# Graph attention layer: splitting the output weights on ScalarE and VectorE instead of GpSimd

**Trace summary.** The page is one execution under the profiler, slowest core; times in us unless marked ns, Lnnn a source line. Parts: engine busy times, 40 slices in busy tenths (PEclk is TensorE's granted clock), DMA queues, the critical chain, the costliest instruction groups (busy, mean ns, idle before and its releaser), DMA issues.

```text
span 2644.1 us, 85939 instructions
## 1 busy us (share of the span) xinstructions
PE 2591.2 (98%) x36620; PEld 2222.1 (84%) x36620; DVE 2344.5 (89%) x3432; ACT 2082.1 (79%) x1999; POOL 144.8 (5%) x150
## 2 busy tenths in 40 slices
PE   7999997999999999999999999999999999999998
PEld 3555555999999999999999999999999999944443
DVE  6777767999999999999999999999999998766666
ACT  5556567999999999999999999999999999622222
POOL 2441004000000000000000000000000000000000
PEclk9999998999999999999999999999999999999999
DMA  7876762121111112111111111121111111455554
GB/s 234 225 201 178 186 155 74 33 45 32 37 40 37 33 37 45 32 37 34 44 33 37 42 35 34 35 45 33 37 37 41 33 32 37 115 144 154 155 148 130
DMA packets 319517, 204.58 MB, mean 77 GB/s; under 512 B 280848, under 2 KB 281360, under 8 KB 315280
## 3 DMA queue, kind: packets, MB, share of 16 engines
q1 hardware_dynamic: 298512, 127.21, 20.5%
q0 software_dynamic: 7040, 41.95, 7.3%
q10 hardware_dynamic: 13824, 33.56, 3.3%
HBM read 164.13 MB, written 55.31 MB: 83 GB/s over the span
## 4 chain that ended last, share of the span: by engine, by line
PE 76%; issue 15%; DMA 4%; POOL 2%; DVE 2%; ACT 1%; ACTq 0%; POOLq 0%; SPq 0%
PE ps L992 70%; DMA adj_in<-in_adj 4%; PE ps L911 2%; PE ps L913 2%; PE ps L912 2%; DMA seq_d<-seq_o 1%; ACT adj_in L452 1%; PE ps L901 0%; POOL rstd L433 0%; PE ps L929 0%; DVE prod L616 0%; ACT seq_o L469 0%; POOL rhs L417 0%; POOL vbuf L410 0%; POOL adj_odd L357 0%
## 5 line engine op out<-in xcount | busy, mean ns | idle before, releaser
L521 ACT ACTIVATE state<-s1row,s 128x1024 int8<-128x1024 f32 x1536 | 1617.4, 1137 | 45.2 <-PE ps L992 44.9
L992 PE MATMUL ps<-rhs,state 128*128 128x130 f16 x16384 | 1220.9, 220 | 16.8 <-DVE neg L729 12.7
L992 PE MATMUL ps<-rhs,neg 128*128 128x130 f16 x16384 | 1222.2, 220 | 0.0
L992 PEld LDWEIGHTS ps<-rhs,state 128*128 128x128 fp8e4 x16384 | 1004.6, 97 | 17.4 <-issue 17.2
L992 PEld LDWEIGHTS ps<-rhs,neg 128*128 128x128 fp8e4 x16384 | 1004.4, 97 | 0.0
L721 DVE SCALAR_TENSOR_TENSOR state<-state,adjT 128x1024 uint32<-128x1024 uint32 x512 | 627.1, 1225 | 20.7 <-ACT state L521 13.2
L710 DVE TENSOR_SCALAR state<-s1row,s 128x1024 uint8<-128x1024 f32 x512 | 385.0, 752 | 0.3 <-DVE rhs L683 0.3
L729 DVE TENSOR_SCALAR neg<-state 128x2048 uint16<-128x2048 uint16 x512 | 352.8, 689 | 9.0 <-DVE state L721 0.5
L911 PE MATMUL ps<-w_hi,xT_hi 128*128 128x512 f16 x496 | 189.1, 381 | 16.4 <-DVE xT_lo L606 16.3
L546 ACT ACTIVATE ev<-ps 128x1040 f32<-128x1040 f32 x128 | 132.9, 1038 | 85.9 <-PE ps L992 85.9
L912 PE MATMUL ps<-o_w,hT_hi 128*128 128x512 f16 x512 | 194.0, 379 | 0.0
(11 more groups left out here) (102 smaller groups left out, 1770.3 us busy)
## 6 DMA issues: line engine op xcount, KB each, us to landing
s1row<-s_d SPq DMA_DIRECT2D x63, 512.0 KB, 4.3
xin<-in_x SPq DMA_DIRECT2D x32, 512.0 KB, 5.1
adj_in<-in_adj POOLq DMA_DIRECT2D x16, 1024.0 KB, 14.3
adj_odd<-in_adj POOLq DMA_DIRECT2D x16, 1024.0 KB, 9.8
seq_d<-seq_o ACTq DMA_DIRECT2D x64, 256.0 KB, 4.7
hid_d<-vbuf SPq DMA_DIRECT2D x128, 128.0 KB, 2.6
xres<-in_x SPq DMA_DIRECT2D x32, 512.0 KB, 5.1
out<-ybuf ACTq DMA_DIRECT2D x32, 512.0 KB, 5.0
```

What stands on the lines that cost most here:

```text
L521: nc.scalar.activation(state[:, slot, jj, :].bitcast(I8), s1row[:, slot_row, :], ACT.Sign, scale=-1.0, bias=ns2[:, head, j:j + 1]).then_in ...
L992: return nc.tensor.matmul(ps[:, k, br * V2:(br + 1) * V2], m[:, sl, jj, k * P:(k + 1) * P].bitcast(F8), rhs[:, par, j, br, :], start=start ...
```

**Old kernel.**

| what | value |
|---|---|
| measured time, median of 3 (lowest to highest) | 2649.26 us (2648.19 to 2652.07) |
| the profiled execution: its own time; span of its trace | 2646.28 us; 2644.1 us |
| busy over the span: PE, VectorE, ACT, GpSimd | 2591.2, 2344.5, 2082.1, 144.8 us |
| mean granted TensorE clock | 0.994 |
| start of `fix_adj` (L593) for the pairs 2 to 7 | 86.43, 110.77, 135.46, 160.56, 186.18, 212.54 us |
| TensorE's wait for `xT_lo` in the first stage | 16.3 us, 7 times, longest 5.6 us |
| GpSimd's split of the weights, three instructions, x8 | 2844, 1051, 2166 ns each (mean) |
| VectorE's L616 on 128x512 where GpSimd is idle; beside the split | 0.69 us; 1.11, 1.67, 2.39 us |

**Task.**

```python
# N = 4096 nodes, D_IN = 1024, H = 16 heads of DH = 64
seq = (x @ W_seq).reshape(N, H, DH)
score1 = jnp.einsum('nhd,d->hn', seq, a1)
score2 = jnp.einsum('nhd,d->hn', seq, a2)
scores = leaky_relu(score1[:, :, None] + score2[:, None, :], 0.2)
scores = scores + (1.0 - adj)[None, :, :] * -65500.0
attn = softmax(scores, axis=-1)
hidden = jnp.einsum('hij,jhd->ihd', attn, seq).reshape(N, D_IN)
hidden = elu(hidden @ W_out + b_out)
out = layernorm(x + hidden, axis=-1)
```

**Patch.** GpSimd no longer computes the split; it keeps the reads and the stores. At the end of each even tile t from 2 to 16, ACT writes the high part (scaled by 256) and VectorE the low part in one instruction. GpSimd waits for VectorE (`wo_split`) before it stores the parts, and again before the next read; ACT waits for the read and for the stores of the split before.

```diff
--- before.py
+++ after.py
@@ -170,6 +170,8 @@
 
         s1T = state[:, 2, :, :].rearrange("p b c -> p (b c)")[:, 0:4 * 4 * P].bitcast(F32)\
             .rearrange("p (k c) -> p k c", k=4)
+        wo_hi, wo_lo = (part.rearrange("p i (a c) -> p i a c", a=2) for part in wo_part)
+        wo_whole = wo_raw.rearrange("p (i a) c -> p i a c", a=2)
         ph13.close()
 
         ph4 = ExitStack()
@@ -205,7 +207,7 @@
             s1_stored col_stored s1rep_written first_step first_made cmp_act cmp_dve
             pos_made neg_made neg_used rhs_step rhs_made v_step bank_ready bank_free
             mix_step den_step hout_made hid_stored stage_loaded
-            wo_read wo_step wo_stored wo_loaded b_loaded half_made o_written
+            wo_read wo_hi_made wo_split wo_stored wo_loaded b_loaded half_made o_written
             z_made e_in_made e_made y_made y2_made bn_made mv_made rstd_made nmr_made yn_made
             """.split()
         s = type("Sems", (), {n: sem(n) for n in names})
@@ -367,20 +369,12 @@
             pool.dma_start(adj_in[:, 1, :], adj_t[1, 0, :, :]).then_inc(adj_loaded[1], DMA)
 
             for k in range(KT):
+                if k:
+                    pool.wait_ge(s.wo_split, k)
                 pool.dma_start(wo_raw, w_out[k * P:(k + 1) * P, :].rearrange("p (a c) -> p a c", a=4))\
                     .then_inc(s.wo_read, DMA)
                 load_adj(k)
-                pool.wait_ge(s.wo_read, (k + 1) * DMA)
-                nc.gpsimd.tensor_scalar(wo_raw, wo_raw, W_SCALE, None, ALU.mult).then_inc(s.wo_step, 1)
-                pool.wait_ge(s.wo_step, 3 * k + 1)
-                if k:
-                    pool.wait_ge(s.wo_stored, 2 * k * DMA)
-                hi, lo = (w.rearrange("p i (a c) -> p i a c", a=2) for w in wo_part)
-                whole = wo_raw.rearrange("p (i a) c -> p i a c", a=2)
-                nc.gpsimd.tensor_copy(hi, whole).then_inc(s.wo_step, 1)
-                pool.wait_ge(s.wo_step, 3 * k + 2)
-                nc.gpsimd.tensor_tensor(lo, whole, hi, ALU.subtract).then_inc(s.wo_step, 1)
-                pool.wait_ge(s.wo_step, 3 * k + 3)
+                pool.wait_ge(s.wo_split, k + 1)
                 for i, part in enumerate(wo_part):
                     pool.dma_start(wo_d[i, k, :, :].rearrange("p (a c) -> p a c", a=2), part)\
                         .then_inc(s.wo_stored, DMA)
@@ -488,6 +482,12 @@
                 if t == 1:
                     degrees(0, 0)
                     degrees(0, 1)
+                if t % 2 == 0 and 2 <= t < 2 + 2 * KT:
+                    k = t // 2 - 1
+                    act.wait_ge(s.wo_read, (k + 1) * DMA)
+                    if k:
+                        act.wait_ge(s.wo_stored, 2 * k * DMA)
+                    nc.scalar.activation(wo_hi, wo_whole, ACT.Copy, scale=W_SCALE).then_inc(s.wo_hi_made, 1)
                 for n in end:
                     adj_copy(n // 4, n % 4)
 
@@ -632,6 +632,11 @@
                 if 0 < t < NT - 1:
                     x_low(t + 1, (t + 1) % 2)
                 scores(t, 1)
+                if t % 2 == 0 and 2 <= t < 2 + 2 * KT:
+                    k = t // 2 - 1
+                    dve.wait_ge(s.wo_hi_made, k + 1)
+                    nc.vector.scalar_tensor_tensor(out=wo_lo, in0=wo_whole, scalar=W_SCALE, in1=wo_hi,
+                                                   op0=ALU.mult, op1=ALU.subtract).then_inc(s.wo_split, 1)
 
             x_low(0, 0)
             for k in range(KT):
```

**After the run.** The edit cost 0.75% of the run time.

| | kernel before | changed kernel |
|---|---|---|
| measured time, median of 4 (lowest to highest) | 2649.24 us (2648.19 to 2652.07) | 2669.99 us (2666.17 to 2672.67) |
| ratio to before, 95% interval | | 1.0075 (1.006 to 1.0089) |
| span of the profiled execution | 2644.1 us | 2666.5 us |
| busy: ACT, VectorE, GpSimd | 2082.1, 2344.5, 144.8 us | 2091.5, 2340.2, 95.2 us |
| start of `fix_adj`, pairs 1 to 8 | 62.08, 86.43, 110.77, 135.46, 160.56, 186.18, 212.54, 238.89 | 63.03, 89.48, 117.37, 147.57, 175.34, 205.40, 232.57, 261.94 |

The change is slower by 20.7 us. By the starts of `fix_adj`, the first stage ends 21.8 us later (434.66 - 412.89), about all of the 22.4 us by which the spans differ. The seven spacings between pairs 1 and 8 took 176.8 us before and take 198.9 us now: 25.3 and 28.4 us each.

The account below looks back on a forecast made before the run. It took a ring of even rows' landing, sums, copy and issues as the bound, 24.8 us becoming 28.5 to 29.5. Seven pairs add 24 to 30 us, with the last stores' delay about +28: 2677 us, range 2660 to 2694.

Parts of the forecast that it names:

- The direction: Whole kernel: slower, given a chance of 0.92, against 0.04 for faster and 0.04 for within 0.2%.
- the ring: First stage: even rows' landing, sums, copy and next issues bound each pair, 24.8 us before, 28.5 to 29.5 us after.
- The sum: First stage: 24 to 30 us over seven pairs, with the last stores' delay about +28 us.
- The later issue of the even rows: GpSimd's queue: even adjacency rows issued near 115.4 us instead of 112.76, 2.7 us later.
- VectorE's split (about 1.2 us): End of an even tile: the split adds about 1.2 us after the second half's scores, ending near 111.4 us.
- the transfers' issues: GpSimd, before the adjacency rows: two stores, 1.24 us to the next issue, then the weight read, 0.95 us.
- 1 MB of weights ahead on the queue: Even rows' landing: weights stand ahead of them on the same queue instead of behind, 1 to 2 us more.
- the last stores: After the seven pairs: their delay is added to 24 to 30 us, making the sum about +28 us.
- The strongest way to the other side: First stage: faster landing hides later loads and VectorE's relief counts, about 2642 us; faster was given 0.04.
- VectorE's relief: VectorE instructions beside GpSimd's split: no longer stretched, 0.4 to 1.7 us in each of eight pairs.

**Why the prediction was right.**

The prediction was 2677 us, in a range of 2660 to 2694; 2669.99 us were measured. The direction and the ring as the mechanism held. The sum, +28 us against 20.7, was too large, and one term of the other sign was missing.

**Main cause.** For each pair of adjacency rows the first stage runs a ring: even rows land, ScalarE sums them, copies the projection out and sums the odd rows, GpSimd issues the next loads. In the changed kernel GpSimd issues two weight stores and a weight read between VectorE's split and those loads. The loads are issued 2.5 us later and take 1.1 us longer to land. The spacing of the pairs, 25.3 us before and near the 24.3 us that TensorE needs for two tiles (from 62.01 to 86.36 us the chain before runs through TensorE alone), became 28.4 us, and the loss is paid in each of seven pairs. With the adjacency loads put back in front and nothing else changed, the changed kernel took 2655.97 us (ratio to before 1.002, 1.0011 to 1.003) instead of 2669.99. With the stores held back in the kernel before, and GpSimd still splitting, that kernel took 2667.18 us (1.0057, 1.0041 to 1.0074). So the order makes 14 to 17 of the 20.7 us. What is left when the order is undone is 5.8 us; the split's new work on ScalarE is part of it.

**The ring as the limit: right.** The prediction took this ring, and not TensorE, for the limit of the stage and put it at 24.8 us before and 28.5 to 29.5 us after. Seven spacings from 62.08 to 238.89 us average 25.3 us, and those from 63.03 to 261.94 us average 28.4 us, at the lower end.

**The later issue of the even rows: right in size.** It was forecast 2.7 us later. From the start of the copy to the issue took 6.69 and 6.49 us before, 9.35 and 8.76 us after: 2.5 us later on average. The parts differ from the forecast, which counted VectorE's split (about 1.2 us) and then 2.2 us for the transfers' issues, less what GpSimd had waited for the odd sum. The order alone, with the stores held back in the kernel before, makes the issue 1.8 us later. The split's work alone, with the adjacency loads in front in the changed kernel, makes it 0.85 us later (7.44 us): there the loads don't wait for VectorE's split but only for the odd sum, which comes behind ScalarE's new part. The prediction gave ScalarE's part no term of its own. Its price over seven rings would be 6 us, and that kernel is 5.8 us slower than before; but its seven spacings took 10.7 us more, two of them held up by late landings, so that the two numbers are so close is in part luck.

**1 MB of weights ahead on the queue: about right, at the low end.** 1 to 2 us more to land were forecast. Over the seven loads of even rows issued from 63 to 237 us the mean is 15.8 us after the change and 14.7 us before: 1.1 us. Holding the stores back in the kernel before raised it to 16.2 us, and putting the adjacency loads in front in the changed kernel lowered it to 15.0 us, so it follows the order. Whether the weights delay the rows by standing ahead of them on the queue, or by moving beside them, was not isolated.

**The sum: too large.** The terms were added up to +28 us. By the starts of `fix_adj`, VectorE's correction of each pair: +0.95 us up to pair 1, +22.1 over the seven spacings (24 to 30 forecast), +1.2 from pair 8 to 9 (the last stores), and then a term that was missing, -2.5: from pair 9 to 15 the kernel before took 149.97 us, the changed one 147.45. The kernel before has spacings of 25.6 and 26.7 us there that the changed one lacks, and two landings of 15.1 and 16.5 us (issued at 313.31 and 338.66 us), where the changed one has none over 14.9 us. Why they are faster there is open; no run was made for it.

**The strongest way to the other side: refuted.** It held that the later loads would land faster, since the stores no longer run beside them, and that VectorE's relief of 0.4 to 1.7 us in each of eight pairs would show, with about 2642 us. The loads landed slower, 15.8 against 14.7 us. With GpSimd's arithmetic nearly removed and everything else as before, the kernel took 2648.77 us against 2650.18 (ratio 0.9996, 0.9985 to 1.0006). VectorE's L616 fell from 100.3 to 89.0 us busy, and its idle time before it rose from 84.4 to 95.6 us. The chain of that run goes through the landing of the even rows in all seven rings, so VectorE was not the last to arrive there.

**What to carry to other kernels.**

Before arithmetic moves off an engine that also issues transfers, write down what that engine issues after each wait, and which of those transfers somebody is already waiting for. Here removing nearly all of 6 us of arithmetic per split gained nothing that can be told, while three issues ahead of an urgent load cost 14 to 17 us in all. Put the loads with the shortest slack first and the stores that nobody waits for behind them; a nearly saturated ring (24.5 us at its shortest on the chain, beside 24.3 us of matmuls) has to be looked for as a ring, since no engine's busy time shows it.

**What the runs showed of the hardware.**

**An issue on GpSimd that starts beside VectorE's correction ends just after it.** In the kernel before:

```profile
111.03 1.55 POOL L357 DMA_DIRECT2D adj_odd<-in_adj  x1 [13.11 <-ACT adj_in L452]
111.17 1.29 DVE L600 TENSOR_SCALAR adj_in<-adj_in,floor 128x4096 f16<-128x4096 uint16 x1
...
112.76 0.53 POOL L360 DMA_DIRECT2D adj_in<-in_adj  x1 [0.18 <-issue]
```

The issue took 1.55 us and ended at 112.58 us, 0.12 us after VectorE's instruction (112.46); the like issue just behind it, with no such instruction beside it, took 0.53 us. The first pair is an exception: there the issue (48.76 us) took 0.53 us and the correction (48.90 us) 2.59 instead of 1.29 us, with GpSimd's split right behind the issue. The Trainium skill, "SBUF — State Buffer", sections "SBUF: two separate sides" and "A bandwidth-pool intuition that's wrong (but worth ruling out)", says that GpSimd can't write its descriptors while VectorE holds the shared ports in a two-port mode, and is free about 115 ns after it ends; the trace agrees, with 0.12 us. In the changed kernel the pair of stores stands in that place and took 2.35 us, against 1.48 us where it was issued behind (119.50 us, adjacency loads first), while the odd rows' issue fell to 0.64 us. So the three transfers ahead cost less than their own issue times, 1.24 + 0.95 us: from the first of GpSimd's issues to that of the even rows it is 3.48 us (117.59 to 121.07) against 1.73 us before (111.03 to 112.76), as the wait for VectorE is paid once, by the issue that comes first.

**Stalls of TensorE were followed by its lower clock, but not all.** After a stall of 5.63 us, ended by `xT_lo` at 211.77 us, the changed kernel's granted clock was 0.50 of full speed, the 1.2 GHz level. These are the stretches around it (us; busy and count of PE, PEld, DVE, ACT, POOL; granted clock, DMA share, GB/s):

```profile
206.00:212.00 6.00, 0.37 (x2) 0.13 (x2) 5.86 (x8) 3.35 (x4) 3.12 (x4) 0.80 0.85 253
212.00:216.00 4.00, 4.00 (x10) 1.36 (x9) 3.06 (x5) 0.00 (x0) 0.00 (x0) 0.50 1.02 220
216.00:220.00 4.00, 4.00 (x22) 2.23 (x21) 0.00 (x0) 0.55 (x1) 0.00 (x0) 0.94 1.03 229
```

The length of the last stall does not decide it. In the kernel before, a stall of 2.12 us ended at 168.62 us and the clock stayed at 1.00; in the changed kernel one of 2.02 us ended at 95.85 us, and the clock fell:

```profile
94.00:97.00 3.00, 1.15 (x6) 0.57 (x7) 2.97 (x4) 0.46 (x1) 0.00 (x0) 1.00 1.04 262
97.00:100.00 3.00, 3.00 (x9) 1.08 (x8) 2.17 (x4) 0.00 (x0) 0.00 (x0) 0.50 0.98 197
```

Over 62 to 240 us it was 1.00 before and 0.95 after. In the pair that starts at 205.40 us the chain ran through TensorE and not through the landing of the even rows, so there the slow clock is part of the loss: eleven matmuls on the chain took 4.84 us (211.77 to 216.61), at 0.43 us each, where at full clock they take 0.22 us each. That is about 2.3 us, an estimate from these rows; how much of the 20.7 us the clock makes in all was not isolated.
